# Feed-forward as one pipeline behind the head attention, with the centring folded into matrices

### What is the reference?

```python
h = _L0_tok_ref(x, emb_table, W_in, b_oah)                     # token graph
h = h + _L0_attn_ref(_layernorm(h), Wq, Wk, Wv, Wo)            # causal relu attention
h = h + _L0_ffn_ref(_layernorm(h), ...)                        # the part below

# _L0_ffn_ref
sx = einsum('bsh,ndh->bnsd', x, hl_w) + hl_b
...                                                            # q, k, v; 4 experts of softmax attention per head
mixed = einsum('bnsed,bnse->bnsd', out, gs)                    # gate softmax over the experts
resid = sx[arange(nh), arange(nh)]
hn = layernorm(mixed + resid, ln_g, ln_b)                      # first norm, over D = 16
fx = hn as (b, s, nh, d);  pm = fx == 0
hx = relu(where(pm, 0, fx @ fc1_w.T + fc1_b))
hx = where(pm, 0, hx @ fc2_w.T + fc2_b)
hx = layernorm(hx + fx, fnorm_g, fnorm_b)                      # second norm, over D = 16
fg = softmax(hx.reshape(b, s, h) @ fgate_w.T)
return hx * fg per head
```

### Which lines change?

The feed-forward no longer is a block of its own: its instructions follow those of the head attention on each engine, without a barrier and fully unrolled, and its small weights are loaded at the start of the head attention. Its tiles lie in the memory of the head attention's queries and keys. POOL makes the last addition of the mixing, the residual add and the square inside the head-attention loop; VectorE sums the squares there and POOL takes the root by a power of -0.5. The mean of the first norm is taken out by the matrix `sel` of an existing product and by centring the residual once; the mean of the second norm by using a centring matrix in place of the identity in the product that turns hx + fx back. All 16 groups then go through one pipeline, of which a step has the offsets listed with each engine.

```diff
+def centering(n):
+    return np.kron(np.eye(n // D), np.eye(D) - 1.0 / D).astype(np.float32)
...
+        res = sb("c_res", [T, H])
+        res_sum = sb("c_res_sum", [T, NH])
+        sq = sb("c_sq", [T, 2, GB * H])
+        var = sb("c_var", [T, 2, GB * NH])
+        QK = sb("c_qk", [128, 4 * GB * (NE + 1) * T])
...
-        Q = sb("c_q", [128, 4, GB, NE * T])
-        K = sb("c_k", [128, 4, GB, T])
+        Q = QK[:, 0:4 * GB * NE * T].rearrange("p (u b c) -> p u b c", u=4, b=GB)
+        K = QK[:, 4 * GB * NE * T:].rearrange("p (u b c) -> p u b c", u=4, b=GB)
...
+                ffn["weights_sync"](sp)
...
+                    pool.wait_ge(S["half"], g + 1)
+                    z = mix[:, GB * g:GB * (g + 1), :]
+                    pool.tensor_tensor(z.rearrange("p b (n d) -> p b n d", n=NH), oz[:, u, :, 0, :, 0:D], oz[:, u, :, 1, :, 0:D], ALU.add).then_inc(S["mix"], 1)
+                    if g == 0:
+                        pool.wait_ge(S["res"], 1)
+                    pool.wait_ge(S["mix"], g + 1)
+                    pool.tensor_tensor(z, z, res[:].rearrange("p (o c) -> p o c", o=1).to_broadcast([T, GB, H]), ALU.add).then_inc(S["z"], 1)
+                    pool.wait_ge(S["z"], g + 1)
+                    at_least(pool, S["var"], g - 1)
+                    pool.tensor_tensor(sq[:, u].rearrange("p (b c) -> p b c", b=GB), z, z, ALU.mult).then_inc(S["sq"], 1)
+                def roots(g, u):
+                    pool.wait_ge(S["var"], g + 1)
+                    pool.tensor_scalar(var[:, u], var[:, u], 1.0 / D, 1e-8, ALU.mult, ALU.add).then_inc(S["eps"], 1)
+                    pool.wait_ge(S["eps"], g + 1)
+                    pool.tensor_tensor(rstd[:, GB * NH * g:GB * NH * (g + 1)], var[:, u],
+                                       cst[:, C_NHALF:C_NHALF + 1].to_broadcast([T, GB * NH]), ALU.pow).then_inc(S["rstd"], 1)
                 def step(g, q, front):
                     if not (isinstance(g, int) and g == 0):
                         mixing(g - 1, (q - 1) % 2)
+                    if g >= 2:
+                        roots(g - 2, q % 2)
                 periods(pool, step)
                 mixing(NG - 1, (NG - 1) % 2)
+                def last_roots():
+                    roots(NG - 2, (NG - 2) % 2)
+                    roots(NG - 1, (NG - 1) % 2)
+                ffn["pool"](pool, last_roots)
...
+                        dve.wait_ge(S["res0"], 2)
+                        dve.tensor_reduce(res_sum[:], res[:].rearrange("p (n d) -> p n d", n=NH), X, ALU.add).then_inc(S["res1"], 1)
+                        dve.wait_ge(S["res1"], 1)
+                        dve.scalar_tensor_tensor(res[:].rearrange("p (n d) -> p n d", n=NH),
+                                                 res_sum[:].rearrange("p (n o) -> p n o", o=1).to_broadcast([T, NH, D]), -1.0 / D,
+                                                 res[:].rearrange("p (n d) -> p n d", n=NH), ALU.mult, ALU.add).then_inc(S["res"], 1)
...
-                def mixed(g, u):
-                    dve.wait_ge(S["half"], g + 1)
-                    m = mix[:, bass.ds(GB * g, GB), :].rearrange("p b (n d) -> p b n d", n=NH)
-                    dve.tensor_tensor(m, oz[:, u, :, 0, :, 0:D], oz[:, u, :, 1, :, 0:D], ALU.add).then_inc(S["mix"], 1)
+                def variance(g, u):
+                    dve.wait_ge(S["sq"], g + 1)
+                    at_least(dve, S["rstd"], g - 1)
+                    dve.tensor_reduce(var[:, u], sq[:, u].rearrange("p (c d) -> p c d", d=D), X, ALU.add).then_inc(S["var"], 1)
...
-                        if b == 0 and not first and not second:
-                            mixed(g - 2, u)
+                        if b == 2 and not first and not second:
+                            variance(g - 2, u)
...
+                def last_variances():
+                    variance(NG - 2, (NG - 2) % 2)
+                    variance(NG - 1, (NG - 1) % 2)
+                ffn["vector"](dve, last_variances, lambda n: dve.wait_ge(S["rstd"], n))
...
+    fx, y1, y2, hx = units(0, 4), units(4, 2), units(6, 2), units(8, 2)
+    r1, r2, m2, sq, fo, o = units(10, 1)[:, 0], units(11, 1)[:, 0], units(12, 1)[:, 0], units(13, 1)[:, 0], units(14, 1)[:, 0], units(15, 2)
...
+    ident, center = cst[:, C_ID:C_ID + 128], cst[:, C_CENTER:C_CENTER + 128]
+    TURN1, FIRST, SECOND, BACK, TURN2, FINAL = ps[0], ps[1], ps[2], (ps[3], ps[7]), ps[4], (ps[5], ps[6])
...
+    def steps(eng, order):
+        for i in range(DG + 4):
+            for late, f in order:
+                if 0 <= i - late < DG:
+                    f(i - late)
...
+    def gpsimd(pool, last_roots):
+        def total(g):
+            pool.wait_ge(S["hx"], g + 1)
+            at_least(pool, S["ps_b"], g - 1)
+            pool.tensor_tensor(hx[:, g % 2], hx[:, g % 2], fx[:, g % 4], ALU.add).then_inc(S["sum"], 1)
+        def roots(g):
+            if g == 0:
+                last_roots()
+            pool.wait_ge(S["var"], g + 1)
+            at_least(pool, S["y2"], g)
+            pool.tensor_scalar(var[:], var[:], 1.0 / D, 1e-8, ALU.mult, ALU.add).then_inc(S["v"], 1)
+            pool.wait_ge(S["v"], g + 1)
+            pool.tensor_tensor(rstd2[:], var[:], cst[:, C_NHALF:C_NHALF + 1].to_broadcast([T, HB]), ALU.pow).then_inc(S["rstd"], 1)
+        def add_stream(g):
+            pool.wait_ge(S["o1"], 2 * g + 2)
+            pool.tensor_tensor(o[:, g % 2].rearrange("p (b c) -> p b c", b=DB), o[:, g % 2].rearrange("p (b c) -> p b c", b=DB),
+                               H_all[:, g * DB:(g + 1) * DB, :], ALU.add).then_inc(S["o2"], 1)
+        steps(pool, [(2, total), (2, roots), (4, add_stream)])
...
+        def scaled1(g):
+            if g == 2:
+                last_variances()
+            wait_roots(2 * g + 2)
+            at_least(dve, S["ps_t1"], g - 1)
+            dve.tensor_tensor(heads(y1[:, g % 2]), flat(mix, g), each(rstd[:, g * HB:(g + 1) * HB]), ALU.mult).then_inc(S["y1"], 1)
+        def hidden(g):
+            dve.wait_ge(S["r1"], g + 1)
+            at_least(dve, S["ps_m2"], g)
+            dve.scalar_tensor_tensor(r2, fx[:, g % 4], 0.0, r1, ALU.not_equal, ALU.mult).then_inc(S["r2"], 1)
+        def second(g):
+            dve.wait_ge(S["m2"], g + 1)
+            at_least(dve, S["ps_b"], g - 1)
+            dve.scalar_tensor_tensor(hx[:, g % 2], fx[:, g % 4], 0.0, m2, ALU.not_equal, ALU.mult).then_inc(S["hx"], 1)
+        def variance(g):
+            dve.wait_ge(S["sq"], g + 1)
+            at_least(dve, S["rstd"], g)
+            dve.tensor_reduce(var[:], heads(sq), X, ALU.add).then_inc(S["var"], 1)
+        def scaled2(g):
+            dve.wait_ge(S["rstd"], g + 1)
+            at_least(dve, S["ps_t2"], g - 1)
+            dve.tensor_tensor(heads(y2[:, g % 2]), heads(BACK[g % 2]), each(rstd2[:]), ALU.mult).then_inc(S["y2"], 1)
...
+        steps(dve, [(2, second), (3, scaled2), (1, hidden), (0, scaled1), (4, gates), (2, variance), (3, logits)])
...
+        def first(g):
+            act.wait_ge(S["ps_t1"], g + 1)
+            at_least(act, S["sum"], g - 3)
+            act.activation(fx[:, g % 4], TURN1, ACT.Identity, bias=vec[:, 1:2], scale=vec[:, 0:1]).then_inc(S["fx"], 1)
...
+        def square(g):
+            act.wait_ge(S["ps_b"], g + 1)
+            at_least(act, S["var"], g)
+            act.activation(sq, BACK[g % 2], ACT.Square).then_inc(S["sq"], 1)
...
+        steps(act, [(1, hidden), (3, last), (2, square), (1, second), (0, first), (3, gates)])
...
+        def back(g):
+            pe.wait_ge(S["sum"], g + 1)
+            at_least(pe, S["y2"], g - 1)
+            for p in range(NP):
+                c = slice(p * T, (p + 1) * T)
+                m = pe.matmul(BACK[g % 2][:, c], hx[:, g % 2, c], center, start=True, stop=True)
+            m.then_inc(S["ps_b"], 1)
...
+        steps(pe, [(1, first), (3, turn2), (2, back), (1, second), (0, turn1), (3, final)])
...
-        own[0:D, :, 0:D] = np.eye(D)[:, None, :]
+        own[0:D, :, 0:D] = centering(D)[:, None, :]
```

More of the change, by code:

```diff
@@ L35 @@
 C_ONEHOT, C_TRI, C_LOW = 388, 516, 644
-N_CONST = 644 + 512
+C_CENTER = 644 + 512
+N_CONST = C_CENTER + 128
 NEVER = -1.0e30
@@ L584, in head_attention @@
                     "ps_mx mx ps_ct ct cmax0 cmax1 ps_s ex ps_o om ps_z rs oz "
-                    "lg0 lg1 lm lg2 eg ls li gs prod half mix")
+                    "lg0 lg1 lm lg2 eg ls li gs prod half mix z sq var eps rstd res0 res1 res")
+        ffn = feed_forward(nc, ctx, ins, M, ps, out, QK)
         ident = cst[:, C_ID:C_ID + 128]
@@ L631, in _ @@
                 periods(sp, step)
+                ffn["sync"](sp)
             @block.gpsimd
@@ L876, in _ @@
                 gates(NG - 1, (NG - 1) % 2)
+                ffn["scalar"](act)
             @block.tensor
@@ L1050, in _, with feed_forward @@
                 natural(NG - 1, 3)
-def feed_forward(nc, ins, M, ps, out):
-    H_all, cst, mix, res = M["H"], M["cst"], M["mix"], M["res"]
+                ffn["tensor"](pe)
+def feed_forward(nc, ctx, ins, M, ps, out, scratch):
```

(268 more changed lines are left out.)

17 lines of the change are left out of this document (9 added, 8 removed).

### What did one profiled run look like?

How to read it: one execution, slowest core, us unless ns; L and a number is a source line. 1 busy time by engine, 2 the same in 40 slices (tenths; PEclk the granted TensorE clock), 3 DMA queues, 4 the chain that set the end, 5 groups by cost and what they waited for, 6 DMA issues and landing times. The chain is left out here.

```text
span 1243.4 us, 26764 instructions
## 1 busy us (share of the span) xinstructions
PE 1017.9 (82%) x9086; PEld 669.0 (54%) x9086; DVE 921.0 (74%) x2764; ACT 506.2 (41%) x842; POOL 172.9 (14%) x226
## 2 busy tenths in 40 slices
PE   5889689946999999999999999999999970087754
PEld 4888579944555555555555545555555440054454
DVE  6999689963577777776777777767777655967788
ACT  0111134402555455555554555555545440333222
POOL 1111200010021121111211211112112127000000
PEclk9655589965999999999999999999999995599978
DMA  4333000000000000000000000000000000000024
GB/s 124 102 97 99 11 1 0 0 13 18 12 20 12 16 16 12 20 11 12 19 12 16 15 12 19 11 12 20 12 17 15 11 3 1 0 1 0 0 48 88
DMA packets 52711, 28.77 MB, mean 23 GB/s; under 512 B 41826, under 2 KB 44274, under 8 KB 52610
## 3 DMA queue, kind: packets, MB, share of 16 engines
q1 hardware_dynamic: 41090, 21.11, 7.0%
q10 hardware_dynamic: 11520, 6.30, 1.8%
HBM read 13.75 MB, written 4.19 MB: 14 GB/s over the span
## 5 line engine op out<-in xcount | busy, mean ns | idle before, releaser
L840 ACT ACTIVATE c_p<-bank 128x1024 f32<-128x1024 f32 x256 | 248.1, 1021 | 259.3 <-PE bank L955 259.3
L704 DVE TENSOR_REDUCE c_nmax<-bank 128x4 f32<-128x512 f32 (+3 forms) x512 | 222.6, 483 | 10.7 <-PE bank L940 10.7
L646 POOL TENSOR_TENSOR c_oz<-c_oz,c_gs 128x256 f32<-128x256 f32 x128 | 78.1, 642 | 649.8 <-DVE c_gs L749 649.8
L951 PE MATMUL bank<-c_q,c_k 32*128 32x512 f32 x1024 | 146.9, 642 | 23.0 <-issue 13.0
L939 PE MATMUL bank<-c_kbd,c_q 128*128 128x512 bf16 (+3 forms) x512 | 131.8, 310 | 27.1 <-DVE c_nmax L704 26.8
L722 DVE RECIPROCAL c_rs<-bank 128x16 f32<-128x16 f32 x128 | 32.9, 257 | 153.6 <-PE bank L970 153.6
L970 PE MATMUL bank<-c_sel,c_om 128*128 128x84 f32 x1024 | 143.6, 283 | 1.0 <-DVE c_om L713 0.8
L963 PE MATMUL bank<-c_p,c_v 128*32 128x512 f32 x1024 | 136.4, 604 | 3.9 <-ACT c_p L840 3.9
L970 PEld LDWEIGHTS bank<-c_sel,c_om 128*128 128x128 f32 x1024 | 123.9, 191 | 15.1 <-DVE c_om L713 2.0
L713 DVE TENSOR_TENSOR c_om<-bank,c_live 128x512 f32<-128x512 f32 x128 | 87.7, 685 | 38.3 <-PE bank L963 38.2
L951 PEld LDWEIGHTS bank<-c_q,c_k 32*128 32x128 f32 x1024 | 41.9, 183 | 134.4 <-issue 69.7
(11 more groups left out here) (188 smaller groups left out, 1721.5 us busy)
## 6 DMA issues: line engine op xcount, KB each, us to landing
c_kbd<-c_k SPq DMA_DIRECT2D x128, 64.0 KB, 2.0
a_id_rows<-in_x SPq DMA_DIRECT2D x16, 256.0 KB, 3.2
a_id_rows<-in_x ACTq DMA_DIRECT2D x16, 256.0 KB, 3.3
c_q<-c_nmax_t SPq DMA_DIRECT2D x256, 4.0 KB
out_h<-d_o SPq DMA_DIRECT2D x16, 256.0 KB, 3.1
a_pe_rows<-in_table ACTq DMA_DIRECT2D x64, 32.0 KB, 1.9
a_pe_rows<-in_table SPq DMA_DIRECT2D x64, 32.0 KB, 2.2
cst<-in_consts SPq DMA_DIRECT2D x1, 578.0 KB, 3.8
```

What stands on the lines that cost most here:

```text
L646: i = pool.tensor_tensor(o, o, w.to_broadcast([T, NE, NH, D]), ALU.mult)
L704: i = dve.tensor_reduce(nmax[:, u, b // 2, :, b % 2, a], MB[(3 * b + j) % 2][:, at:at + NH * w] .rearrange("p (n w) -> p n w", n=NH), X, A ...
L840: act.activation(P[:, b % 2, 2 * h:2 * h + 2, :].rearrange("p n c -> p (n c)"), banks[:, 2 * h * 512:(2 * h + 2) * 512], ACT.Exp).then_inc ...
L951: pe.matmul(ps[n], K[r, q, b, :], Q[r, q, b, :], start=True, stop=False, skip_group_check=True)
```

### How fast was the old version?

| | before |
|---|---|
| time, median of 3 runs | 1244.35 us (1240.76 to 1245.62) |
| time of the profiled execution | 1245.23 us |
| its span, first to last instruction | 1243.4 us |
| TensorE matmul busy | 1017.9 us (82%) |
| VectorE busy | 921.0 us (74%) |
| ScalarE busy | 506.2 us (41%) |
| POOL busy | 172.9 us (14%) |
| mean granted TensorE clock | 0.894 |

### What was expected?

No engine was saturated; a ring through POOL, about 7.2 us per step, was to bound the new pipeline. From 1032 us, 130 us gave 1162, plus 2 from span to time and 3 allowed for contention: 1166 us, range 1148 to 1188.

### What happened to the run time?

The edit cost 0.7% of the run time.

| | before | after |
|---|---|---|
| time, median of 11 runs each | 1243.66 us (1238.86 to 1247.63) | 1252.9 us (1247.01 to 1254.13) |
| ratio after / before | | 1.007, 95% interval 1.005 to 1.0091 |
| span of the profiled execution | 1243.4 us | 1250.5 us |
| TensorE / VectorE busy | 1017.9 / 921.0 us | 1034.2 / 861.6 us |
| POOL busy | 172.9 us | 462.8 us |

What follows compares the result with a forecast made beforehand.

Steps and rivals of the forecast that it cites:

- POOL's roots at 0.6 us per group: In the new feed-forward pipeline, the second norm's roots on POOL were estimated at 0.6 us per group of eight sequences.
- The new period is set by a ring through POOL's queue: In the new pipeline, POOL's adds, back products, square, reduction and roots close a loop of 5.8 us before hops and slowdown.
- The step is 7.2 us: In the new pipeline, each group was to take about 7.2 us, hops and VectorE's slowdown beside a busy POOL included.
- the forecast's 1.0: In the new pipeline, TensorE's back products were to take about 1.0 us of each step.
- the 1.4 us that it had allowed for hops and slowdown: In the new pipeline, hops and VectorE's slowdown beside a busy POOL were to raise each step from 5.8 to 7.2 us.
- VectorE's work per group, forecast at 5.5 us: In the new pipeline, VectorE's passes, scaled stores and gate operations were to total some 5.5 us, against about 10 before.
- 130 us from the loop's end to the finish, 36 of them to fill and drain the pipeline: After the head loop, from 1032 us: three filling steps 12 us, thirteen full steps 94, drain 24, together 130 us.
- The head loop pays about 3 us for POOL's added work, 2.5 us a group: In the head loop, POOL gains about 2.5 us per group of 21, TensorE sets the pace, 3 us contention allowed in all.
- A slower kernel, 1263 us: Pipeline at TensorE's lower clock, 12.5 us steps without overlap, VectorE 1 us slower per loop round: 1263 us; chance of slower 0.02.

### Why was the prediction wrong?

The forecast was 1166 us, with a range to 1188; the kernel took 1252.9, and became slower where faster was given 0.96. The main cause is one term: the root of the second norm, taken on POOL by a power of -0.5. The forecast put POOL's roots at 0.6 us per group, an estimate that no row supported. The power alone takes 5.42 us on 128x32 values, and it lies in the closed ring that sets the step: POOL's add of hx and fx, the centring products, their squares and sums, the power, POOL's output add, and the next add. With a multiplication of the same size in the power's place, which takes 0.24 us and leaves the root out, the kernel took 1170.03 us, 82.9 below the changed kernel and 4 above the forecast.

Point by point:

- *The new period is set by a ring through POOL's queue.* Right in kind. The chain of waits showed it at 12.19 us, not 7.2. Moving POOL's output add ahead of the roots, with no work left out, took the step to 10.90 us and the kernel to 1236.75.
- *The step is 7.2 us.* Wrong by 5 us, and the power accounts for it: it takes 4.8 us more than the 0.6 put down for the whole root, and with the multiplication the step was 6.84 us. The products, 2.09 us for the forecast's 1.0, fitted into the 1.4 us that it had allowed for hops and slowdown. With the multiplication the step was set by VectorE, busy 20.7 of 24 us, rather than by the ring, so that the step then came near 7.2 is in part luck. VectorE's work per group, forecast at 5.5 us, came to 5.9 there.
- *130 us from the loop's end to the finish, 36 of them to fill and drain the pipeline.* 218 us in the changed kernel; 134 us with the multiplication (1032.7 to 1167.0 us). There thirteen steps of 6.84 us make 89, which leaves 45 us for filling and draining: 9 more than forecast; POOL's queue holds the head loop's last two powers in the filling (3.31 and 2.89 us). The shorter steps made up for half of that, so the 1170 us lies as near to the forecast as it does partly by luck.
- *The head loop pays about 3 us for POOL's added work, 2.5 us a group.* It pays none that the trace shows: VectorE's gate weights run from 345.7 to 1031.95 us, before the change from 345.5 to 1032.02. POOL gained 150 us in 620, that is 5.5 us for each of the 27 groups in them; 2.90 of these are the first norm's power on 16 values, the same mis-sized term, and the rest, 2.6, is what was forecast. TensorE, busy 579 of the 620 us in both kernels, sets the loop's pace, so these powers cost no time there, where the feed-forward's cost 83 us.
- *A slower kernel, 1263 us, would come from TensorE staying at its lower clock, with steps of 12.5 us.* Measured were 1252.9 us and steps of 12.19, but for another reason: the forecast of this case was near by luck. The granted clock of the pipeline was 0.78 on average, a mixture of the two levels, but that followed from the ring: between its bursts TensorE waited 3 to 4 us in each full step for rows from VectorE, which waited for the power. With the multiplication alone the clock was 1.00. It did lengthen the ring: the centring products took 2.09 us, and 1.16 with the multiplication.

The step that failed is therefore the mis-sized root. The trace before had rows to size it by. Two show POOL (least, median and most ns, first and last start), two the old roots, which ScalarE and VectorE took once for each norm, for all groups together (busy us, mean ns):

```profile
L184 POOL TENSOR_TENSOR a_inv<-a_inv,cst x32: 688/688/734, 21.0 to 141.3; 128x2 f32<-128x2 f32 x32
...
L646 POOL TENSOR_TENSOR c_oz<-c_oz,c_gs x128: 639/642/646, 345.8 to 1034.1; 128x256 f32<-128x256 f32 x128
...
L1155 DVE RECIPROCAL d_rstd<-d_root 128x512 f32<-128x512 f32 x2 | 6.7, 3352 | 1.5 <-ACT d_root L1251 1.5
...
L1251 ACT ACTIVATE d_root<-d_var 128x512 f32<-128x512 f32 x2 | 1.3, 630 | 1.2 <-DVE d_var L1151 1.2
```

The token graph's POOL power (L184) on 2 values per partition took 0.69 us, longer than POOL's product of 256 values (0.64 us). So the power on 32 values could not be expected under 0.69 us, more than the 0.6 put down for the whole root, and in proportion to its values it would have taken 11 us. An old root of all 512 values per partition took 0.63 us on ScalarE, 3.35 for VectorE's reciprocal and three VectorE operations of 0.69 for the Newton step, about 6 us in all. For the second norm the change put sixteen powers of 5.42 us, 87 us of POOL, in the place of these 6. Whether such a root, taken group by group, would fit into the new pipeline was not tried. ScalarE is busy only 7.4 of 24 us there, but the trace before has a table load of 1.28 us ahead of its square root, and what such loads would cost in each step is not shown.

The Trainium skill's page "GPSIMD Engine Reference", section "Elementwise — side-by-side cycle accounting", gives about 2.6 cycles per element for a two-input `tensor_tensor`; at the 1.2 GHz that it reckons with, an estimate of 1.11 us for 512 values. The additions here come near: 1.26 us, 2.5 ns a value. The power does not belong to that class: 5.42 us for 32 values is 169 ns a value.

The powers of the first norm have a smaller share that was not tried on its own: the last two of them and the first power of the second norm run from 1046.8 to 1059.2 us in the filling of the pipeline, during which VectorE idles 10.48 us.

### What carries over to other kernels?

An operation on few values is not a small one until a row has said so: price every operation on its engine from a row of the same operation, and where only another size is there, bound it by that row. When an operation moves to another engine, set its old row beside the new price: here 6 us for all groups stood against 5.42 us for each. Before putting an operation on an engine that looks idle, find whether its result closes a ring; there its latency counts once per step, while off the path, as in the head loop here, it cost no time. In an in-order queue, work that is ready early goes ahead of an operation that waits.

### What did the runs show of the hardware?

- POOL's power costs time per value: 0.69 us on 2 values per partition (kernel before), 2.90 on 16 and 5.42 on 32 (kernel after). The differences give 2.21 / 14 = 0.158 and 2.52 / 16 = 0.158 us per value; an addition of 512 values takes 0.0025 us a value. The multiplication on 32 values took 0.24 us. The rows of the two larger sizes:

```profile
L682 POOL TENSOR_TENSOR rstd<-c_var,cst x32: 2893/2904/3314, 375.8 to 1050.5; 128x16 f32<-128x16 f32 x32
...
L1188 POOL TENSOR_TENSOR d_rstd<-d_var,cst x16: 5414/5424/5429, 1053.8 to 1233.4; 128x32 f32<-128x32 f32 x16
```

- VectorE and POOL hold each other up in operations that read two tiles of SBUF. In the kernel after, the first norm's scaling on VectorE (L1205) took 1.75 us beside POOL's add and 0.68 where no add ran, and POOL's own add 1.71 against 1.27. VectorE's scaling from PSUM (L1225), with one tile in SBUF, took 0.69 us beside POOL's output add. From the timeline of the kernel after:

```profile
1046.66 0.68 DVE L1205 TENSOR_TENSOR c_qk<-mix,rstd 128x512 f32<-128x512 f32 x1
...
1046.80 3.31 POOL L682 TENSOR_TENSOR rstd<-c_var,cst 128x16 f32<-128x16 f32 x1
...
1105.14 0.69 DVE L1225 TENSOR_TENSOR c_qk<-bank,d_rstd 128x512 f32<-128x512 f32 x1 [2.35 <-POOL d_rstd L1188]
...
1105.74 1.14 DVE L1210 SCALAR_TENSOR_TENSOR c_qk<-c_qk 128x512 f32<-128x512 f32 x1
...
1106.81 1.75 DVE L1205 TENSOR_TENSOR c_qk<-mix,rstd 128x512 f32<-128x512 f32 x1
...
1113.34 0.68 DVE L1215 SCALAR_TENSOR_TENSOR c_qk<-c_qk 128x512 f32<-128x512 f32 x1
```

The last row is an operation with two tiles in SBUF, like L1210, in the middle of a power (POOL's L1188 from 1111.88 to 1117.30) and is not slowed at all. The Trainium skill's page "SBUF — State Buffer", section "SBUF: two separate sides", says that whichever of the two starts first holds the shared ports for its whole instruction. The additions fit that: L1205 ends 0.6 us after POOL's add, which ended at 1108.00. The power, which has two inputs in SBUF as well, does not, and here the measurement decides. Only at its start was a power held up: the one that began while L1205 ran (first two rows) took 3.31 us, the next one of its size 2.89. When in its course a power needs the ports stays open.
